# Softmax attention of one layer rebuilt: probabilities as the weights of the context product, sums from columns of ones, keys spread on GpSimd, a new order on every engine

## The diff under test

The context product is turned round. The transposed probabilities of one image and three heads (108 x 36) are the weights, and the masked values, now 48 columns with three more columns of ones per head, are the moving side, 51 columns. Its result has tokens on the partitions, and the three extra columns hold the sums of the exponentials. VectorE's sum over the probabilities and its multiplication of all 432 of them fall away; it inverts 12 sums and multiplies 192 context values per pair. The context is then transposed back by two transposes of TensorE per pair. The mask of the values is shrunk from 2 x 96 columns to 51, and the product with it from 768 to 384 elements per row and pair. The keys are spread by GpSimd, one operation of 432 elements per row and chunk for each pair, instead of 12 operations of VectorE per group; GpSimd's copies of the tokens are made per pair too. Buffers of queries, keys and context are doubled, and the order of all engines runs across the groups: logits are made two pairs ahead, values one pair, and a group's projections and the output product of the group before stand between the pairs.

Of the rebuilt functions the added and kept lines are shown, cut to the parts whose operation or place is new; the removed ones are in the listing above. TensorE's products for keys, queries, values and the transposes of the probabilities, and ScalarE's evictions and exponentials, are the same operations as before. The transposes write psum banks of their own (VALUES 2, TURNED 3, CTX 4, CTX_TURNED 5; projections and output share 6 and 7).

```diff
...
+    H3, PAIRS, V = 3 * L, GB // 2, 3 * DH + 3
+    s = carve(m.scratch[:], {f"{k}{j}": v for j in range(2) for k, v in (
+        ("x3", (P, (2, 2, 3, L), F32)), ("apart", (P, (2, 2, 6, L), F32)), ("q", (P, (2, N), F32)),
...
...
+    def groups(engine, group):
+        group(0, 0, True, False)
+        with engine.Fori(0, GROUPS // 2 - 1) as i:
+            group(2 * i + 1, 1, False, False)
+            group(2 * i + 2, 0, False, False)
+        group(GROUPS - 1, 1, False, True)
...
+            def copy(g, p):
+                r = p % 2
+                pool.wait_ge(S["values"], at(g, p) + 1)
+                own_wait(pool, S["pool_turn"])
                 for c in range(2):
+                    nc.gpsimd.tensor_copy(s[f"x3{r}"][:, c, :, :, :],
+                                          x[:, c, tokens(g, p)].rearrange("p (b a l) -> p b a l", a=1, l=L)
+                                          .broadcast_to([P, 2, 3, L])).then_inc(S["copied"], 1)
+            def keys_apart(g, parity, p):
+                r = p % 2
+                pool.wait_ge(S["k_out"], 2 * g + 2)
+                pool.wait_ge(S["logits"], at(g, p) + 1)
+                for c in range(2):
+                    k = s[f"k{parity}"][:, c, p * PAIR:p * PAIR + PAIR].rearrange("p (b a l) -> p b a l", a=1, l=L)
+                    head = w["head"].rearrange("p (b h l) -> p b h l", b=1, l=1)
+                    nc.gpsimd.tensor_tensor(s[f"apart{r}"][:, c, :, :, :], k.broadcast_to([P, 2, 6, L]),
+                                            head.broadcast_to([P, 2, 6, L]), ALU.mult).then_inc(S["apart"], 1)
+            def group(i, parity, first, final):
+                for p in range(PAIRS):
+                    if p + 2 < PAIRS or not final:
+                        copy(*later(i, p, 2))
+                    if p + 3 < PAIRS or not final:
+                        g, n = later(i, p, 3)
+                        keys_apart(g, parity if p + 3 < PAIRS else 1 - parity, n)
+            for p in range(2):
...
+            def logits(g, parity, p, early):
+                r = p % 2
+                pe.wait_ge(S["q_out"], 2 * g + 2)
+                pe.wait_ge(S["apart"], 2 * at(g, p) + 2)
+                if not early:
+                    pe.wait_ge(S["sub"], at(g, p) - 1)
+                for c in range(2):
+                    for b in range(2):
+                        lo = (2 * p + b) * L
+                        last = nc.tensor.matmul(m.psum[64 * b:64 * b + L, r, c * 216:c * 216 + 216],
+                                                s[f"q{parity}"][:, c, lo:lo + L],
+                                                s[f"apart{r}"][:, c, b, :, :].rearrange("p h l -> p (h l)"),
+                                                start=True, stop=True)
+                last.then_inc(S["logits"], 1)
...
+            def context(g, p):
+                r = p % 2
+                pe.wait_ge(S["v_apart"], at(g, p) + 1)
+                pe.wait_ge(S["turned_out"], at(g, p) + 1)
+                pe.wait_ge(S["normed"], at(g, p))
+                for q in range(4):
                     for b in range(2):
+                        last = nc.tensor.matmul(m.psum[64 * b:64 * b + L, CTX, q * V:q * V + V],
+                                                s[f"turned{r}"][:, q, 64 * b:64 * b + L],
+                                                s[f"v{r}"][:, 4 * b + q, :], start=True, stop=True)
+                last.then_inc(S["ctx"], 1)
+            def turn_context(g, p):
+                r = p % 2
+                pe.wait_ge(S["normed"], at(g, p) + 1)
+                pe.wait_ge(S["context"], 2 * at(g, p))
+                for c in range(2):
+                    last = nc.tensor.transpose(m.psum[0:P, CTX_TURNED, c * 128:c * 128 + 100],
+                                               s[f"ctx{r}"][:, 6 * c:6 * c + 6, :].rearrange("p h d -> p (h d)"),
+                                               m.identity[0:100, 0:100])
+                last.then_inc(S["ctx_turned"], 1)
+            def out(g, parity, c, late):
+                pe.wait_ge(S["context"], 2 * PAIRS * g + 2 * PAIRS)
+                if late:
+                    pe.wait_ge(S["out"], 2 * g + c + 1)
+                else:
+                    pe.wait_ge(S["q_out"], 2 * g + 6)
+                bank = m.psum[0:P, WIDE_BANK + c, 0:N]
+                for k in range(2):
+                    nc.tensor.matmul(bank, w["Wo"][:, k, c * P:c * P + P], s[f"context{parity}"][:, k, :],
+                                     start=k == 0, stop=False)
+                    nc.tensor.matmul(bank, w["Wm"][:, k, c * P:c * P + P], mix[:, k, span(g, N)],
+                                     start=False, stop=False)
+                nc.tensor.matmul(bank, w["bom"][:, c * P:c * P + P], mask_rows[:, span(g, N)],
+                                 start=False, stop=True).then_inc(S["product"], 1)
+            def group(i, parity, first, final):
                 for p in range(PAIRS):
+                    if p or not first:
+                        turn_context(*earlier(i, p))
+                    turn(i, p)
                     if p + 2 < PAIRS:
+                        logits(i, parity, p + 2, False)
+                    elif not final:
+                        logits(i + 1, 1 - parity, p + 2 - PAIRS, False)
+                    if p + 1 < PAIRS or not final:
+                        values(*later(i, p, 1))
+                    if p == 0 and not final:
+                        keys(i + 1, first)
+                    if p == 1 and not final:
+                        queries(i + 1)
+                    if p >= 2 and not first:
+                        out(i - 1, 1 - parity, p - 2, final)
+                    context(i, p)
+            keys(0, True)
...
+            def normalize(g, p, early):
+                r = p % 2
+                ctx = m.psum[0:100, CTX, 0:4 * V].rearrange("p (q f) -> p q f", q=4)
+                inverse = s[f"inverse{r}"].rearrange("p (q h) -> p q h", q=4)
+                dve.wait_ge(S["ctx"], at(g, p) + 1)
+                nc.vector.reciprocal(inverse, ctx[:, :, 3 * DH:V]).then_inc(S["inverse"], 1)
+                if not early:
+                    dve.wait_ge(S["ctx_turned"], at(g, p) - 1)
+                dve.wait_ge(S["inverse"], at(g, p) + 1)
+                nc.vector.tensor_tensor(s[f"ctx{r}"].rearrange("p (q h) d -> p q h d", q=4),
+                                        ctx[:, :, 0:3 * DH].rearrange("p q (h d) -> p q h d", h=3),
+                                        s[f"inverse{r}"].rearrange("p (q h d) -> p q h d", q=4, d=1)
+                                        .broadcast_to([100, 4, 3, DH]), ALU.mult).then_inc(S["normed"], 1)
+            def context(g, parity, p, early):
+                dve.wait_ge(S["ctx_turned"], at(g, p) + 1)
+                if p == 0 and not early:
+                    dve.wait_ge(S["product"], 2 * g)
                 for c in range(2):
+                    both = m.psum[0:P, CTX_TURNED, c * 128:c * 128 + 128].rearrange("p (b l) -> p b l", l=64)[:, :, 0:L]
+                    nc.vector.scalar_tensor_tensor(
+                        out=by_image(s[f"context{parity}"][:, c, p * PAIR:p * PAIR + PAIR]), in0=both,
+                        scalar=w["bv"][:, c:c + 1], in1=by_image(mask[:, tokens(g, p)]),
+                        op0=ALU.add, op1=ALU.mult).then_inc(S["context"], 1)
...
+            def group(i, parity, first, final):
                 for p in range(PAIRS):
+                    if p:
+                        context(i, parity, p - 1, first)
+                    elif not first:
+                        context(i - 1, 1 - parity, PAIRS - 1, False)
...
+    r, f = np.arange(3 * L)[:, None] // L, np.arange(3 * DH + 3)[None, :]
+    o["c_vmask"] = f32(np.where(f < 3 * DH, f // DH, f - 3 * DH) == r)
...
```

More of the change, by code:

```diff
@@ L798, in softmax_attention_block @@
 def softmax_attention_block(nc, m, w, load, x, x0, mix, mask, mask_rows, dst):
[L804 to L810, removed]
@@ L811, in softmax_attention_block @@
-    names = ("copied", "q", "k", "qk_out", "apart", "logits", "values", "v_apart", "max", "sub", "exp", "sum",
-             "recip", "prob", "turned", "turned_out", "ctx", "ctx_out", "product", "out", "bq")
+    H3, PAIRS, V = 3 * L, GB // 2, 3 * DH + 3
+    s = carve(m.scratch[:], {f"{k}{j}": v for j in range(2) for k, v in (
+        ("x3", (P, (2, 2, 3, L), F32)), ("apart", (P, (2, 2, 6, L), F32)), ("q", (P, (2, N), F32)),
+        ("k", (P, (2, N), F32)), ("context", (P, (2, N), F32)), ("max", (100, (HEADS,), F32)),
+        ("inverse", (100, (HEADS,), F32)), ("prob", (100, (HEADS, L), F32)), ("turned", (H3, (4, 100), F32)),
+        ("v", (H3, (8, V), F32)), ("ctx", (100, (HEADS, DH), F32)))} | {"bq": (P, (2,), F32)})
@@ L813, in softmax_attention_block @@
+    names = ("pool_turn", "set", "bq", "k", "q", "k_out", "q_out", "copied", "apart", "logits", "max", "sub", "exp",
```

(170 more changed lines are left out.)

95 lines of the change are left out of this document (20 added, 75 removed).

## The program it belongs to

```python
q = (normed @ Wq + bq).reshape(b, l, H, dh)
kk = (normed @ Wk + bk).reshape(b, l, H, dh)
v = (normed @ Wv + bv).reshape(b, l, H, dh)
logits = jnp.einsum('blhd,bmhd->bhlm', q, kk) / jnp.sqrt(jnp.float32(dh))
probs = jax.nn.softmax(logits, axis=-1)
ctx = jnp.einsum('bhlm,bmhd->blhd', probs, v).reshape(b, l, d)
attn_out = ctx @ Wo + bo
...
mix_out = (normed + scores[..., None] * pooled[:, None, :]) @ Wm + bm
merged = jnp.where(attn_mask[..., None], attn_out, mix_out)
h = hidden_states + merged
```

## Where the time went without the edit

| | us |
|---|---|
| time, median of 3 runs | 3489.22 (3481.86 to 3497.74) |
| the profiled execution's own time | 3497.75 |
| its span in the trace | 3495.9 |
| PE busy | 2553.8 (73%) |
| PE weight load busy | 1677.6 (48%) |
| DVE busy | 1593.6 (46%) |
| ACT busy | 994.3 (28%) |
| POOL busy | 753.3 (22%) |
| mean granted TensorE clock | 0.827 |

### One profiled run, no edit

The page is one execution under the profiler, slowest core; times in us unless marked ns, Lnnn a source line. Parts: engine busy times, 40 slices in busy tenths (PEclk is TensorE's granted clock), DMA queues, the critical chain, the costliest instruction groups (busy, mean ns, idle before and its releaser), DMA issues. The chain is left out here.

```text
span 3495.9 us, 41837 instructions
## 1 busy us (share of the span) xinstructions
PE 2553.8 (73%) x11078; PEld 1677.6 (48%) x11078; DVE 1593.6 (46%) x3000; ACT 994.3 (28%) x2124; POOL 753.3 (22%) x746
## 2 busy tenths in 40 slices
PE   7873888888799978978857767439997411878854
PEld 4641666644355555634523333327876210457622
DVE  2556444412699823303679999311111476111143
ACT  1242111143333322323565555212221100112201
POOL 0001000010000010000037777321111377012373
PEclk9786666688799989989879999669999555889976
DMA  4133000021000030000000000025553200034387
GB/s 176 41 127 112 0 0 0 0 95 71 0 0 0 0 89 27 14 4 7 5 0 0 0 0 0 16 92 152 169 159 106 53 8 9 0 111 154 110 63 60
DMA packets 78106, 177.52 MB, mean 51 GB/s; under 512 B 31603, under 2 KB 48707, under 8 KB 74115
## 3 DMA queue, kind: packets, MB, share of 16 engines
q1 hardware_dynamic: 57728, 147.86, 12.7%
q0 software_dynamic: 14720, 21.63, 5.5%
q10 hardware_dynamic: 5600, 7.38, 0.6%
HBM read 125.05 MB, written 51.77 MB: 51 GB/s over the span
## 5 line engine op out<-in xcount | busy, mean ns | idle before, releaser
L2706 DVE TENSOR_TENSOR scratch<-scratch,psum 128x384 f32<-128x384 f32 (+1 forms) x128 | 70.9, 554 | 522.9 <-ACT scratch L2680 522.9
L2030 POOL TENSOR_TENSOR scratch<-scratch 128x864 f32<-128x864 f32 x128 | 262.0, 2050 | 105.6 <-DVE scratch L2073 91.1
L2073 DVE TENSOR_TENSOR_SCAN scratch<-psum,scratch 128x864 f32<-128x864 f32 x128 | 250.5, 1957 | 16.8 <-issue 3.3
L1183 PE MATMUL psum<-scratch,weights 128*96 128x288 f32 x768 | 240.0, 437 | 20.3 <-DVE scratch L1249 20.3
L2631 PE MATMUL psum<-scratch,full 128*128 128x192 f32 (+1 forms) x1024 | 209.5, 350 | 46.2 <-ACT scratch L2671 27.6
L2598 POOL DMA_INDIRECT scratch<-rows,scratch x100 | 91.1, 911 | 559.0 <-DMA scratch<-tokens 521.0
L1999 ACT ACTIVATE psum<-full,rates 128x280 f32 (+1 forms) x384 | 170.4, 485 | 130.2 <-DVE scratch L2073 130.2
L2631 PEld LDWEIGHTS psum<-scratch,full 128*128 128x128 f32 (+1 forms) x1024 | 170.1, 194 | 76.6 <-issue 76.6
L1931 PE MATMUL psum<-scratch,identity 128*128 128x512 f32 (+1 forms) x512 | 206.0, 527 | 0.0
L452 PE MATMUL psum<-full,weights 96*116 x384 | 135.7, 517 | 88.7 <-DVE scratch L487 45.4
L2645 PE MATMUL psum<-full,scratch 128*96 128x192 f32 (+1 forms) x1024 | 172.4, 328 | 0.0
(11 more groups left out here) (403 smaller groups left out, 4766.4 us busy)
## 6 DMA issues: line engine op xcount, KB each, us to landing
y<-zeros SPq DMA_DIRECT2D x30, 1152.0 KB, 6.9
full<-a_w SPq DMA_DIRECT2D x28, 1152.0 KB, 5.0
full<-a_w SPq DMA_DIRECT2D x28, 576.0 KB
full<-f_Wgu SPq DMA_DIRECT2D x22, 696.0 KB, 4.4
full<-f_W SPq DMA_DIRECT2D x16, 576.0 KB, 4.1
full<-f_Wdown SPq DMA_DIRECT2D x22, 348.0 KB
y<-scratch ACTq DMA_DIRECT2D x50, 144.0 KB, 4.1
scratch<-patches SPq DMA_DIRECT2D x8, 864.0 KB, 4.4
```

What stands on the lines that cost most here:

```text
L1183: last = nc.tensor.matmul(m.psum[0:P, 6 + c, 0:N], w["Wout"][:, q, c * P:c * P + P], s[f"y{q % 2}"], start=q == 0, stop=q == CH - 1)
L2030: nc.gpsimd.tensor_tensor(s[f"b{q % 2}"], s["dtx"], s[f"bc{q % 2}"].broadcast_to([128, C, N]), ALU.mult).then_inc(S["b"], 1)
L2073: nc.vector.tensor_tensor_scan(flat(s[f"h{q % 2}"]), a[q % 2], flat(s[f"b{q % 2}"]), 0.0, ALU.mult, ALU.add).then_inc(S["scan"], 1)
```

## Expected

TensorE was taken to bound the attention block; ten to eleven us saved in each of seven groups, about 5 more in the last, 3 lost in the fill, gave 77 us off 3489, or 3412 us, range 3383 to 3455.

## On the chip

Run time went down by 3.4%.

The kernel takes 3369.76 us (median of 4 runs, 3365.25 to 3372.78) against 3489.23 before: ratio 0.9658, 95% interval 0.9646 to 0.967, 119 us less. That is faster than the predicted range of 3383 to 3455.

The account below looks back on a forecast made before the run.

Parts of the forecast that it names:

- TensorE bounds the block, and the clock is as large a term as the work: Attention block: a steady group of 46.1 us has 40.6 us of TensorE work, at a granted clock of 0.65.
- The order takes away the gap, and the clock stays up: Group starts in the attention block: the order across groups removes TensorE's 3.76 us gap and the waits of the projections.
- The context product falls from 2.78 to 1.0 to 1.4 us: Context product per pair: 2.78 us becomes 1.0 to 1.4, estimated from 0.065 us per load of 36 weight columns.
- 27 to 29 us of TensorE work per group at full clock: TensorE per group: 40.6 us less 4 to 6, all at the higher clock, scaled by 1.55/2.79 where it was low.
- The new wait per pair costs about 1.2 us: After each context product TensorE waits for VectorE's reciprocal and multiplication before transposing: about 1.2 us, 5 us per group.
- A group takes 34 us at full clock; I take 35.5: Attention group: about 34 us with the clock up throughout, about 41 with it mixed as before; 35.5 taken.
- Fill and drain: Ends of the attention block's pipeline: about 5 us more saved in the last group, 3 lost in the fill.
- The strongest rival: New waits of 1.2 us per pair keep 1.2 GHz; groups take 50 us, kernel near 3520 us; slower given 0.04.

## Afterwards

### Why the prediction was right in direction and wrong in size

The main cause of the measured 119 us is that TensorE no longer stands still at the start of each group of 8 images and so runs at 2.4 GHz for more of the attention block: its mean granted clock there rose from 0.65 to 0.85. In the kernel before, it waited 3.8 us in each of the eight groups for the softmax of the first pairs. Within 1.2 us of the end of every one of these waits the clock fell to 0.5, and it stayed there for long stretches, 27.2 and 34.1 us in the two groups from 395 us on. The window with the wait that ends at 439 us, the next one, and those in which the clock came back (start:end, length, busy of PE, PEld, DVE, ACT, POOL, granted clock, DMA share, GB/s):

```profile
436.00:440.00 4.00, 0.64 (x5) 0.67 (x6) 3.86 (x9) 0.58 (x2) 0.00 (x0) 0.96 0.00 0
440.00:444.00 4.00, 4.00 (x16) 2.49 (x15) 0.64 (x2) 0.49 (x1) 0.00 (x0) 0.50 0.00 0
...
468.00:472.00 4.00, 4.00 (x10) 2.29 (x9) 1.97 (x7) 0.99 (x2) 0.00 (x0) 0.50 0.00 0
472.00:476.00 4.00, 4.00 (x13) 2.18 (x12) 2.01 (x7) 0.00 (x0) 0.00 (x0) 0.77 0.00 0
```

Filling that gap with products of no use, and changing nothing else, took the kernel from 3491.5 to 3438.5 us in the same series. Each half of the change (the order across groups; the new softmax and context operations) shortens or removes the gap: the new order with the old operations gave 3410.9 us, where the same 1440 recorded products took 51 us less than before and the waits were 34 us less; the new operations in the old order gave 3404.7 us. In a variant of the latter with waits of 1.9 and 1.1 us at the start of a group the clock was 0.62 and the kernel took 3485.0 us: between these two variants TensorE's waits differ by 33 us (77 and 44) and the block by 91 us (370 and 279).

How the 122 us of the block divide can be estimated from the windows, taking busy time times granted clock as work at full speed: before 324.7 x 0.65 = 211 us, after 219.9 x 0.85 = 187 us. Less work is (211 - 187)/0.65 = 37 us, the clock is 187/0.65 - 187/0.85 = 68 us, and fewer waits 48 - 31 = 17 us. It is an estimate, since short products do not halve in time when the clock doubles (the new context product: 0.90 and 0.57 us).

The second term is the form of the context product. One of the old form added to the finished kernel cost 70 us, part of it through the clock (0.80 instead of 0.85); exchanged for the new one together with the other old operations, it cost 41 us.

The Trainium skill, page "TensorE: Matmul & The Clock Gate", section "HAM oscillation — how this bites in real kernels", describes a kernel whose waits between bursts of products throw TensorE back to the lower clock each time. The trace agrees: 3.8 us of waiting in each group, then value products of 2.79 us that had taken 1.55 ahead of it.

The forecast had this mechanism. What failed is a term of its sum, TensorE's work per group at full clock, which it put at 27 to 29 us and which measured 23.3. Point by point:

- *TensorE bounds the block, and the clock is as large a term as the work.* Right: of 122 us the clock is the largest part by the estimate above (68 against 37 for the work), and VectorE was busy for 98 of 251 us after, and GpSimd for 78.
- *The order takes away the gap, and the clock stays up.* Right in the main. A group at full clock has no wait but the one per pair, but in three of the six steady groups the clock still fell (0.79).
- *The context product falls from 2.78 to 1.0 to 1.4 us.* Mis-sized: it takes 0.57 us at the higher clock and 0.90 at the lower. I had priced a pass by the 0.065 us of a weight load of 36 columns in the logits product, but 16 passes in 0.57 us are 0.036 each, and their 16 loads took 0.43 us, 0.027 each.
- *27 to 29 us of TensorE work per group at full clock.* This was the step that failed most; it measured 23.3. My own terms do not give 27: a group's 40.6 us less 5 is 35.6, of which 70% at the lower clock, scaled by 1.55/2.79, and the rest as it was give 13.8 + 10.7 = 24.5 us. The price of the context product, 0.4 to 0.8 us per pair too high, covers the 1.2 us that then remain to 23.3.
- *The new wait per pair costs about 1.2 us.* It cost 0.80 at full clock, 3.2 us per group instead of 5.
- *A group takes 34 us at full clock; I take 35.5.* It takes 26.5 at full clock: against 34 that is 5.7 less work (29 to 23.3) and 1.8 less waiting. Six groups took 29.9 on average (179.2 us from 386.95 to 566.10), because the clock did fall at times, which gave back 3.4 us where I had added 1.5. The difference of 5.6 us over eight groups is 45 us, close to the 42 by which the kernel was faster than 3412. Fill and drain were as small as forecast: eight groups at 46.1 - 29.9 would save 130 us and the block saved 122; the forecast's own terms leave 8 too.
- *The strongest rival: short waits per pair keep the clock at 1.2 GHz, near 3520 us.* Its mechanism is in part real, but not its size. Where waits of 1.9 and 1.1 us at a group's start were added, the clock was 0.62. With the wait of 0.80 us per pair alone the clock fell behind some of them and not behind most, and the mean was 0.85.

The new operations are worth 41 us on top of the new order (3410.9 to 3369.8), the new order 35 us on top of the new operations with their waits mended (3404.7 to 3369.8); alone each gives 80 to 86. They overlap, and each by itself raises the clock, to 0.75 and 0.79 from 0.65. That this is why they overlap fits the numbers; it is not shown by itself. Keys on GpSimd instead of VectorE was part of all variants of the new kernel and was not tried alone. In the kernel before, VectorE's 3.4 us of spreading keys lay beside TensorE's output product.

### What to carry to other kernels

Where TensorE bounds a stage at a mean granted clock well under 1, price each wait by what runs slower behind it and not by its length: here 33 us more of waits came with a block 91 us longer. Test it by filling the gap with products without use, which took three lines here and needs no new design. Before adding two parts of a rebuild, ask whether they remove the same gap; and work out the last sum of a forecast instead of rounding it.

### What the runs showed of the hardware

- More work for TensorE can cost nothing. A second new context product per pair, 0.39 us each at full clock, left the kernel at 3366.8 us against 3369.8, because the clock in the block was 0.93 instead of 0.85.
- The clock also falls without a long gap. In the kernel after it fell twice in the group from 473.29 us, at 474.6 and 484.8, where the longest wait of the 27 us ahead of the first fall was 0.82 us. That group took 6.7 us longer (33.2 instead of 26.5). The first line here still ran at the higher clock; those from 474.65 on are at the lower:

```profile
468.11 0.93 PE L913 MATMUL psum<-scratch 96*36 96x216 f32 x8
...
473.04 0.57 PE L950 MATMUL psum<-scratch 108*36 108x51 f32 x16
474.41 0.45 PE L961 MATMUL psum<-identity,scratch 100*96 100x100 f32 x2 [0.80 <-DVE scratch L1105]
474.65 0.87 PE L937 MATMUL psum<-identity,scratch 100*108 100x100 f32 x4
475.46 1.66 PE L913 MATMUL psum<-scratch 96*36 96x216 f32 x8
477.05 2.90 PE L926 MATMUL psum<-weights,scratch 96*108 96x192 f32 x8
```

  There are 32 waits for VectorE before this transpose in the block, and 8 falls of the clock. What picks the moment is open. The falls were rarer with the new product doubled (a clock of 0.93); they came in every steady group with the old operations in the new order, although TensorE waited only 14 us in that block (0.75).

- Products whose outputs alternate between partitions 0 to 35 and 64 to 99 seem to overlap. Eight passes of 216 columns (logits, alternating) take 0.86 us to the next product, 449.42 - 448.56; eight of 192 columns onto 108 partitions (values) take 1.39, from 449.42 to the next product at 450.81. The Trainium skill says in "TensorE: Matmul & The Clock Gate", section "Part 3: Packing small matmuls — row/col tiling", that products placed in different column groups run concurrently. The rows fit that; no run isolated it, and the two products differ also in the columns of their weights (36 and 108).
